# Gate weights in four transfers, scaled identities in four batches

## The diff under test

`wih` and `whh` are loaded in halves (one for each half of the features), each with its own semaphore. The halves of `whh` are issued behind the bias rows' table: the first once the first z is made, the second once the first half of `wih` has landed; the next part of x follows them. The identities are made in batches of 1, 2, 3 and 4, each with a signal; the last batch and the two copies for the unit's first state move into step 0, behind the second q. TensorE waits for each half and each batch where it is used: four waits more in the loop. The filler matmuls ahead of the loop are the same in both.

```diff
@@ -202,7 +202,8 @@
         ident = kon[:, K_ID:K_ID + P]
 
         ld_coup, ld_cond, ld_kon = sem("ld_coup"), sem("ld_cond"), sem("ld_kon")
-        ld_grid, ld_ih, ld_hh, ld_bias, ld_att, ld_kb = sem("ld_grid"), sem("ld_ih"), sem("ld_hh"), sem("ld_bias"), sem("ld_att"), sem("ld_kb")
+        ld_grid, ld_bias, ld_att, ld_kb = sem("ld_grid"), sem("ld_bias"), sem("ld_att"), sem("ld_kb")
+        ld_ih, ld_hh = [sem(f"ld_ih{r}") for r in range(R)], [sem(f"ld_hh{r}") for r in range(R)]
         ld_first, ld_lb, ld_x, ld_chunk, ld_rest = sem("ld_first"), sem("ld_lb"), sem("ld_x"), sem("ld_chunk"), sem("ld_rest")
         ld_ix = [sem(f"ld_ix{h}") for h in range(8)]
         zeroed, grid_step, grid_ready, grid_out = sem("zeroed"), sem("grid_step"), sem("grid_ready"), sem("grid_out")
@@ -273,9 +274,13 @@
             sp.dma_start(xT[:, 0:FIRST, :], x[:, 0:FIRST, :]).then_inc(ld_first, 16)
             sp.dma_start(coup[:, :, :], coup_t).then_inc(ld_coup, 16)
             sp.dma_start(bsrc[:, :], gate_b).then_inc(ld_bias, 16)
-            sp.dma_start(wih[:, :, :, :], w_ih).then_inc(ld_ih, 16)
-            sp.dma_start(whh[:, :, :, :], w_hh).then_inc(ld_hh, 16)
+            sp.dma_start(wih[:, 0, :, :], w_ih[:, 0, :, :]).then_inc(ld_ih[0], 16)
+            sp.dma_start(wih[:, 1, :, :], w_ih[:, 1, :, :]).then_inc(ld_ih[1], 16)
             sp.dma_start(bselw[:, :], kbsel).then_inc(ld_kb, 16)
+            sp.wait_ge(z1_ready, 1)
+            sp.dma_start(whh[:, 0, :, :], w_hh[:, 0, :, :]).then_inc(ld_hh[0], 16)
+            sp.wait_ge(ld_ih[0], 16)
+            sp.dma_start(whh[:, 1, :, :], w_hh[:, 1, :, :]).then_inc(ld_hh[1], 16)
             sp.dma_start(xT[:, FIRST:MIDDLE, :], x[:, FIRST:MIDDLE, :]).then_inc(ld_x, 16)
 
             sp.wait_ge(grid_ready, 1)
@@ -582,32 +587,40 @@
                 inject(2, 1, q1[:, :], False)
                 pe.wait_ge(x1_ready, t + 1)
                 if par:
-                    pe.wait_ge(ld_ih, 16)
+                    pe.wait_ge(ld_ih[0], 16)
                 gate_x(par, 0)
 
                 pe.wait_ge(t_ready, t * 4 + 2)
                 couple(2)
                 pe.wait_ge(z34_ready, t + 1)
                 pe.wait_ge(q_kept, t * 4 + 1)
+                if par:
+                    pe.wait_ge(onto_ready, 3)
                 inject(3, 0, z[:, 2, :], True)
                 inject(3, 1, q1[:, :], False)
                 inject(3, 2, q2[:, :], False)
+                if par:
+                    pe.wait_ge(ld_ih[1], 16)
                 gate_x(par, 1)
 
                 pe.wait_ge(t_ready, t * 4 + 3)
                 couple(3)
                 pe.wait_ge(q_kept, t * 4 + 2)
+                if par:
+                    pe.wait_ge(onto_ready, 4)
                 inject(4, 0, z[:, 3, :], True)
                 inject(4, 1, q1[:, :], False)
                 inject(4, 2, q2[:, :], False)
                 inject(4, 3, q3[:, :], False)
                 pe.wait_ge(hT_ready, t + 1)
                 if par:
-                    pe.wait_ge(ld_hh, 16)
+                    pe.wait_ge(ld_hh[0], 16)
                 gate_h(par, 0)
 
                 pe.wait_ge(t_ready, t * 4 + 4)
                 couple(4)
+                if par:
+                    pe.wait_ge(ld_hh[1], 16)
                 gate_h(par, 1)
                 if par:
                     pe.wait_ge(bias_act, 2)
@@ -1038,6 +1051,12 @@
                 cubic(t, 2)
                 gather_p(t, 2)
                 next_q(t, 2)
+                if t == 0:
+                    for n in range(6, 10):
+                        ins = scaled_identity(n)
+                    ins.then_inc(onto_ready, 1)
+                    nc.vector.tensor_copy(hT[:, :], condT[:, :]).then_inc(hT_ready, 2)
+                    nc.vector.transpose(hB[:, :], condT[:, :]).then_inc(h0_ready, 1)
 
                 gather_p(t, 3)
                 cubic(t, 3)
@@ -1054,11 +1073,12 @@
             dve.wait_ge(ld_kon, 16)
             scaled_identity(0).then_inc(onto_ready, 1)
             cubic(0, 1)
-            for n in range(1, len(ONTO)):
+            for n in range(1, 3):
                 ins = scaled_identity(n)
             ins.then_inc(onto_ready, 1)
-            nc.vector.tensor_copy(hT[:, :], condT[:, :]).then_inc(hT_ready, 2)
-            nc.vector.transpose(hB[:, :], condT[:, :]).then_inc(h0_ready, 1)
+            for n in range(3, 6):
+                ins = scaled_identity(n)
+            ins.then_inc(onto_ready, 1)
             for t in range(T):
                 step(t, t >= 2)
             clip(T)
```

## The program it belongs to

```python
def _derivative(q, p, drive, coupling, bias):
    i_couple = jnp.tanh(q) @ coupling.T
    dq = q - q ** 3 / 3.0 - p + drive + i_couple + bias
    dp = EPSILON * (q + ALPHA - BETA * p)
    return (dq, dp)
# _rk4_step: four derivatives, q_next and p_next clipped to +-20
def cell(h, x):
    gi = x @ W_ih + b_ih
    gh = h @ W_hh + b_hh
    i_r, i_z, i_n = jnp.split(gi, 3, axis=-1)
    h_r, h_z, h_n = jnp.split(gh, 3, axis=-1)
    r = jax.nn.sigmoid(i_r + h_r)
    z = jax.nn.sigmoid(i_z + h_z)
    n = jnp.tanh(i_n + r * h_n)
    h_new = (1.0 - z) * n + z * h
    return (h_new, h_new)
x = x + _L0_cond_ref(cond_2048, cond_2048, x, L0_cond_coupling, L0_cond_bias)
x = x + _L1_cond_ref(cond_2048, x, L1_cond_W_ih, L1_cond_W_hh, L1_cond_b_ih, L1_cond_b_hh)
x = x + _L2_cond_ref(x, cond_2048, 1, 1)
x = x + _L3_cond_ref(x, 1, L3_cond_rms_weight, cond_2048, L3_cond_Wk, L3_cond_Wo, L3_cond_ln_gamma, L3_cond_ln_beta)
```

## Where the time went without the edit

| | before |
|---|---|
| time, median of 3 (us) | 189.04 (188.65 to 189.74) |
| the profiled execution's own time (us) | 189.78 |
| its span (us) | 187.9 |
| PE busy | 170.2 us (91%) |
| DVE busy | 144.3 us (77%) |
| ACT busy | 132.2 us (70%) |
| POOL busy | 130.3 us (69%) |
| chain that ended last | PE 66%, DVE 17%, issue 6%, DMA 3% |

### One profiled run, no edit

One profiled execution on the slowest core, in us unless ns is written; L12 is line 12 of the kernel. 1 busy time (PEld: TensorE's weight loads), 2 busy tenths in 40 slices (PEclk: granted clock), 3 DMA queues, 4 the chain that ended last, 5 costly groups with the idle time before them and its releaser, 6 DMA issues.

```text
span 187.9 us, 18745 instructions
## 1 busy us (share of the span) xinstructions
PE 170.2 (91%) x8061; PEld 119.6 (64%) x8061; DVE 144.3 (77%) x783; ACT 132.2 (70%) x589; POOL 130.3 (69%) x343
## 2 busy tenths in 40 slices
PE   7675899999999999999999999999999998997920
PEld 6443667677667666777766677766776765655810
DVE  1744788888888888888888888888888884515894
ACT  4443578888888777888888778878887888633620
POOL 2623466888888788878888788887776774373293
PEclk9999999999999999999999999999999999999995
DMA  5901302330003000300030011001900000000006
GB/s 139 362 23 51 127 0 96 117 112 0 0 2 113 0 0 3 112 0 0 3 112 0 2 46 67 0 3 69 261 5 2 0 2 5 2 3 0 0 0 223
DMA packets 5080, 9.69 MB, mean 52 GB/s; under 512 B 1080, under 2 KB 3136, under 8 KB 5056
## 3 DMA queue, kind: packets, MB, share of 16 engines
q1 hardware_dynamic: 4048, 8.76, 14.3%
q10 hardware_dynamic: 1008, 0.68, 1.2%
HBM read 8.36 MB, written 1.08 MB: 50 GB/s over the span
## 4 chain that ended last, share of the span: by engine, by line
PE 66%; DVE 17%; issue 6%; DMA 3%; ACT 3%; POOL 2%; SPq 1%; DVEq 0%; POOLq 0%
PE p_x L542 21%; PE p_x L534 18%; PE p_gru L560 9%; PE p_gru L554 8%; DVE p_x L962 4%; PE p_x L655 4%; DMA wih<-in_w_ih_dram 3%; DVE q L970 2%; ACT t_full L389 2%; DVE p_x L946 2%; DVE base L949 2%; PE p_gru L549 2%; PE p_x L569 1%; DVE p_x L964 1%; DVE p_x L1146 1%
## 5 line engine op out<-in xcount | busy, mean ns | idle before, releaser
L542 PEld LDWEIGHTS p_x<-t_full,coup 128*32 128x32 f32 x4096 | 46.6, 112 | 29.7 <-ACT t_full L389 28.3
L542 PE MATMUL p_x<-t_full,coup 128*32 128x32 f32 x4096 | 59.8, 198 | 2.3 <-issue 1.3
L389 ACT ACTIVATE t_full<-p_x 128x64 f32<-128x64 f32 x127 | 28.4, 224 | 28.9 <-DVE p_x L962 23.9
L534 PE MATMUL p_x<-z,onto 128*32 128x64 f32 x1024 | 42.5, 229 | 2.6 <-issue 1.3
L534 PE MATMUL p_x<-q,onto 128*32 128x64 f32 x1536 | 42.2, 219 | 0.0
L554 PE MATMUL p_gru<-wih,x 128*32 128x192 f32 x528 | 36.0, 329 | 2.6 <-issue 1.4
L560 PE MATMUL p_gru<-whh,hT 128*32 128x192 f32 x528 | 35.9, 333 | 0.3 <-DVE hT L1012 0.3
L344 ACT ACTIVATE dist<-ixb,kon 128x256 f32<-128x256 f32 x64 | 31.9, 501 | 0.1
L534 PEld LDWEIGHTS p_x<-q,onto 128*32 128x32 f32 x1536 | 31.7, 110 | 0.0
L962 DVE SCALAR_TENSOR_TENSOR p_x<-p_x,g 128x64 f32<-128x64 f32 x96 | 21.5, 224 | 9.7 <-PE p_x L542 5.3
L534 PEld LDWEIGHTS p_x<-z,onto 128*32 128x32 f32 x1024 | 24.0, 108 | 7.5 <-issue 2.7
(11 more groups left out here) (120 smaller groups left out, 294.9 us busy)
## 6 DMA issues: line engine op xcount, KB each, us to landing
ixb<-grid_scratch SPq DMA_DIRECT2D x8, 512.0 KB, 3.7
wih<-in_w_ih_dram SPq DMA_DIRECT2D x1, 768.0 KB, 5.9
whh<-in_w_hh_dram SPq DMA_DIRECT2D x1, 768.0 KB, 7.4
out_dram<-drv SPq DMA_DIRECT2D x4, 128.0 KB, 1.8
out_dram<-drv ACTq DMA_DIRECT2D x4, 128.0 KB, 2.0
xT<-in_x_dram SPq DMA_DIRECT2D x1, 448.0 KB, 4.4
coup<-in_coup_t_dram SPq DMA_DIRECT2D x1, 256.0 KB, 3.5
xT<-in_x_dram SPq DMA_DIRECT2D x1, 256.0 KB, 3.0
```

The source lines that it names most:

```text
L389: nc.scalar.activation(t_full[:, :], src, ACT.Tanh).then_inc(t_ready, 1)
L534: nc.tensor.matmul(bank[s][32 * j:32 * j + 32, :], onto[:, ONTO.index((s, k)), 32 * j:32 * j + 32], source, start=first, stop=False, skip_ ...
L542: ins = nc.tensor.matmul(bank[s][32 * j:32 * j + 32, 32 * rnn:32 * rnn + 32], coup[:, rm, P * rnn + 32 * j:P * rnn + 32 * j + 32], t_full[ ...
```

## On the chip

Run time stayed within half a per cent, down by 0.4%.

The changed kernel took 187.94 us (median of 15 runs, 187.53 to 188.97) against 188.71 us for the kernel before, in 15 runs as well: ratio 0.996, 95% interval 0.9946 to 0.9973. That is 0.8 us, or 0.4%. The two traced executions lie further apart, 188.22 against 189.78 us, because the one of before lies 1.07 us above its median and the one of after 0.28 us; their spans, 186.4 and 187.9 us, overstate the gain by about as much.

The account below looks back on a forecast made before the run. TensorE was taken to set the pace in steady state, with only its first-step idle time shortened: 189.04 - 1.5 (earlier first matmuls) + 0.3 (added waits) = 187.8 us, 8 times in 10 between 186.8 and 189.1.

Parts of the forecast that it names:

- the smaller chance: Whole kernel: a time within 0.5% of before was given 0.34, against 0.58 for faster by over 0.5% and 0.08 for slower.
- The waits of 1.12 us for the identities and 0.56 us for the weights: First step, TensorE: idle before the second injection and the unit's first matmuls, together 1.68 us, the ceiling of the gain.
- The first half of the input weights was to land by 6.8 us: Kernel start: half the weights, not sharing queues with the recurrent ones; first matmuls near 6.9 instead of 8.54, 1.5 us earlier.
- The gap should move with the matmuls: Unit's second half in step 0: TensorE's 1.39 us gap shifts along with the matmuls, hiding the late identities and copies.
- What could eat the gain: Step 0, VectorE: the last four identities and two copies, about 1.5 us, expected to be hidden in TensorE's 1.39 us gap.
- The 0.3 us put on for the four added waits: Loop of 16 trips: cost for all trips, as TensorE's 0.22 to 0.42 us idle before coupling products absorbs waits ahead of them.
- a cost of 0.05 us for a wait: Loop, strongest way to a slower kernel: four waits not absorbed, 64 x 0.05 = 3.2 us against 1.5, ending at 190.7 us.
- the danger that the gap ends at a time set by the transfers in flight: First step, TensorE's gap: the gain can be lost this way; given as the reason for the range's upper bound, 189.1 us.

## Review

### Why the prediction came out as it did

The time forecast, 187.8 us, lay near the measured 187.94 us, and the direction was right; the gain, forecast at 1.2 us, measured 0.8 us, and 0.4% is a change within half a per cent, which had been given the smaller chance. That the time came so near is partly luck: the forecast started from 189.04 us, a median of three runs and 0.33 us above the 188.71 of fifteen, and took off 0.5 us too much. And the way there was wrong in its central step.

- The waits of 1.12 us for the identities and 0.56 us for the weights were taken as time on the path, so that ending them moves everything behind them. They are not on it. In the second half of the unit's first products TensorE runs into a gap, an idle time for which the profile names no producer, and the end of that gap is set elsewhere. With all four halves sent up front TensorE started the unit 1.9 us earlier than before (6.64 against 8.51 us) and left the gap at the same time (11.38 against 11.41), and the kernel took 1.0056 times its time before. With the identities in four batches and the weights loaded as before it started 0.7 us earlier, left the gap at 11.52, and the kernel took 1.0024 times its time.
- The first half of the input weights was to land by 6.8 us; it landed at 7.8 in the changed kernel's trace, and TensorE waited 1.15 us for it, so the start came 0.6 us earlier instead of 1.5. This term was mis-sized, and it varies: with the same transfers ahead of it the half landed at 6.6 and 6.9 us in two other kernels. The first of these left the gap later than the kernel before (12.04 us), so the time doesn't hang on it.
- "The gap should move with the matmuls" is the step that failed. In eight traces the gap ends 2.2 to 2.5 us behind the start of a packet of instructions of 16 KB, taken for TensorE's code, whether TensorE got there at 8.3 or at 9.7 us. The profile counts this packet on the same 16 DMA engines as the loads. In the changed kernel it started to move at 7.95 us, in the kernel before at 8.9. The gap's end moved from 11.41 to 10.36, and the two gaps behind it, which end in the same way, came 1.0 us (14.39 against 15.38) and 1.3 us (18.03 against 19.30) earlier. That is where the time is made: in all eight traced executions the time less the end of the third gap is 170.2 to 170.5 us, while that end lies anywhere from 17.69 to 19.51 us.
- The main cause of the measured gain is that the recurrent weights, and the next part of x behind them, are no longer all sent up front: the ratio is 0.996 with them held back and 1.0056 with the same halves and identities and nothing held back, each against runs of the kernel before beside it. With all of the weights issued by 4.3 us the packet moved at 8.9 to 9.2 us; with the recurrent ones held back it moved at 7.35 to 7.95 in four kernels and at 9.8 in a fifth. That the fetch of code waits behind the loads is inferred from these times; the request for it isn't recorded, and the packet does not wait for empty queues (in the changed kernel the first recurrent half was in flight from 5.05 to 9.95 us).
- Holding back more gave 0.9947 with the second half of the input weights held too and 0.9925 with the recurrent ones held until the second q. That this is better is not shown: the intervals overlap with that of the changed kernel, and with the changed kernel's own transfers, and only the first matmuls made to wait for both halves, it was 0.9935.
- What could eat the gain was judged rightly in part: the last four identities and the copies were done at 9.95 us, ahead of the gap's end at 10.36 (they took 0.9 us, not 1.5). The 0.3 us put on for the four added waits wasn't there: a step takes 4.48 us in both kernels, and no run shows a cost of 0.05 us for a wait. Rightly named, too, was the danger that the gap ends at a time set by the transfers in flight. It was taken for a risk to the gain; as far as the runs show, it is the gain.

What stays open: why the packet moved only at 9.8 us in one traced execution that also held the recurrent weights back (identities made as before; its twelve runs go from 187.78 to 190.02 us, so it may not be typical of them), and what kept it from moving before 7.35 us. For the second question the later gaps give a measure: with the DMA queues idle the third and fourth packets moved 1.1 to 1.3 us behind the gap before. The 7.35 us are 1.67 us behind the loop's first weight load (5.68 us), so by this estimate some 0.4 us is left to gain there, if that load is where the count begins. Whether the identities' batches add anything beside the weights isn't settled either: 0.996 with them and 0.9975 without overlap.

### What to carry to other kernels

Where an engine idles in the first pass through its code and the profile names no producer, look in the DMA view for a packet of instructions ahead of the end of the gap (2.2 to 2.8 us ahead in these traces). If large loads go out early, try issuing first only what the first work needs and holding back the rest until it just lands in time: here that was the difference between a gain of 0.4% and a loss of 0.6%. A wait that ends earlier is worth nothing if the next one ends at a time of its own; follow the chain to the last wait of the stretch before adding up idle times. And one traced execution can lie a microsecond off the median, more than such a change moves.

### What the runs showed of the hardware

The first trip has idle times that later trips don't have, and each ends behind a packet of instructions: three gaps, some 125 weight loads and 125 matmuls apart, of 0.93 to 1.39 us without a matmul in the kernel before and the changed one. The first of them lasted 0.58 us in the kernel whose first matmuls wait for both halves and 2.56 us with all four halves sent up front.

A load's landing varies from execution to execution: the first half of the input weights, 384 KB, took 5.3, 4.1 and 4.4 us in three traces with the same transfers issued ahead of it.

By the Trainium skill's page "DMA: Bandwidth & Descriptors", section "Queues, rings and completion order", a DMA engine takes turns between the queues that have work, packet by packet. No trace here shows the order on one engine.

A long gap cost clock as well. After 3.05 us without a matmul, in the kernel with the weights loaded as in the changed one and the identities made as before, the granted clock was half, 1.2 instead of 2.4 GHz, and it was full again by 15.5 us, with TensorE at work since 12.04. Stretches of that kernel (busy us and instructions of each engine, granted clock, DMA share, GB/s):

```profile
12.00:13.00 1.00, 0.96 (x34) 0.88 (x37) 0.00 (x0) 0.00 (x0) 0.00 (x0) 0.50 0.00 0
13.00:14.00 1.00, 1.00 (x57) 1.00 (x52) 0.52 (x3) 0.34 (x2) 0.00 (x0) 0.50 0.06 16
...
15.50:16.50 1.00, 1.00 (x65) 0.82 (x64) 0.90 (x5) 0.27 (x3) 0.74 (x2) 1.00 0.00 0
```

The same TensorE did 52 weight loads in a microsecond at half clock and 64 in one at full clock. The slow stretch cost little in the end: its next packet had moved at 13.15 us, no second gap is seen in this trace, and the third ended at 19.51 us, 0.2 us later than in the kernel before, although the first had ended 0.6 us later.
